# A post-norm decoder layer on one core: norms of six operations, five of them ended on VectorE, and the last down products in three parts

### What does this kernel compute?

```python
def _layernorm(x, axis=-1, eps=1e-05):
    m = jnp.mean(x, axis=axis, keepdims=True)
    v = jnp.var(x, axis=axis, keepdims=True)
    return (x - m) / jnp.sqrt(v + eps)
...
        h = jax.nn.silu(gate) * up
        return jnp.einsum('bsh,dh->bsd', h, wd)
    x = _layernorm(x + _L0_attn_ref(x, L0_attn_w_qkv, L0_attn_w_o), axis=-1)
    x = _layernorm(x + _L0_xattn_ref(x, ctx_1024, ctx_1024, ...), axis=-1)
    x = _layernorm(x + _L0_ffn_ref(x, L0_ffn_w_gate, L0_ffn_w_up, L0_ffn_w_down), axis=-1)
```

### What does the change do?

- Norms on POOL: two small operations more, which make minus the mean (`minus`) and minus the mean times the inverse deviation (`shift`); the rows are then multiplied and added to, in place of subtracted from and multiplied.
- Five norms (self-attention of sequences 1 and 15, cross-attention of 15, the last of 14 and 15) do only the inverse deviation on POOL; a step `apply` on DVE subtracts and multiplies. The output of the last two is stored in halves.
- The down products of sequences 14 and 15 become three steps `part`, one for each third of the hidden values, into a side that the scores or logits have left; the norm adds that bank to the rows, one half at a time.
- The last split of sequence 15 is done by ACT (high part) and DVE (low part) in place of POOL.
- Most of the places of the first four and the last four sequences are other numbers, and some of the general ones. `FILLED` is empty and makes no work.

```diff
...
+TAIL = (SEQS - 2, SEQS - 1)
+LOWS = ((SEQS - 1, KK - 1),)
+
+APPLIED = (("s", 1), ("s", SEQS - 1), ("c", SEQS - 1), ("y", SEQS - 2), ("y", SEQS - 1))
...
+    ("gate", "", 1): ("c", 30.75), ("up", "", 1): ("c", 31.4), ("gate", "", 2): ("c", 32.8), ("up", "", 2): ("c", 32.8), ("down", ""): ("c", 35.9),
+    ("norm", "y"): ("c", 36.4), ("low", "", 2): ("c", 25.9), ("part", "", 0): ("c", 32.9), ("part", "", 1): ("c", 27.9),
+    ("part", "", 2): ("c", 31.9), ("apply", "s"): ("s", 21.4), ("apply", "c"): ("c", 24.9), ("apply", "y"): ("c", 34.9),
 }
...
+    ("norm", "c"): {0: 22.7, 14: 24.4, 15: 22.5}, ("apply", "y"): {2: 31.9, 13: 35.9, 14: 34.5, 15: 29.5},
+    ("apply", "c"): {1: 21.9, 3: 25.9, 14: 25.4, 15: 24.4}, ("apply", "s"): {1: 22.64, 3: 23.4, 15: 23.64},
+    ("low", "", 2): {0: 27.4, 1: 26.8, 3: 28.9, 12: 27.9, 14: 27.4, 15: 26.9}, ("part", "", 0): {14: 30.4, 15: 27.0},
+    ("part", "", 1): {1: 29.9, 2: 30.9, 14: 30.55, 15: 27.1}, ("part", "", 2): {0: 31.7, 2: 31.8, 3: 31.7, 14: 30.6, 15: 27.2},
 }
...
+                if kind == "part":
+                    if i == 0:
+                        user = [s for s in EXPS if SIDE[s] == TAIL_SIDE[n]][-1]
+                        pe.wait_ge(sem["exps"], AFTER[user, "exps"])
+                    ready, value = rounded(n, i)
+                    pe.wait_ge(sem[ready], value)
+                    for m in range(TT):
+                        tok = slice(m * P, (m + 1) * P)
+                        for k in (2 * i, 2 * i + 1):
+                            for part in (h_hi, h_lo):
+                                last = nc.tensor.matmul(sides[TAIL_SIDE[n]][:, m, 0:D], part[:, k, tok], down_w[:, k, :],
+                                                        start=(k == 0 and part is h_hi), stop=(k == HK - 1 and part is h_lo))
+                        if i == KK - 1 or m == TT - 1:
+                            last.then_inc(sem["parts"], 1)
...
+                if kind == "low":
+                    act.wait_ge(sem["drained"], AFTER[("up", "", n, i), "drained"])
+                    act.wait_ge(sem["parts"], AFTER[("part", "", n - 1, i), "parts"])
+                    mine = hidden[GATE_AT["gate", "", n, i] % 2]
+                    nc.scalar.activation(h_hi[:, 2 * i:2 * i + 2, :], mine[:], ACT.Identity).then_inc(sem["high"], 1)
...
@@ -742,7 +824,27 @@
+                if kind == "low":
+                    mine = hidden[GATE_AT["gate", "", n, i] % 2]
+                    hi, lo = (t[:, 2 * i:2 * i + 2, :] for t in (h_hi, h_lo))
+                    dve.wait_ge(sem["high"], AFTER[step, "high"])
+                    nc.vector.tensor_tensor(lo, mine[:], hi.bitcast(f32), ALU.subtract).then_inc(sem["hidden_late"], 1)
+                if kind == "apply":
+                    mine, mo = rows[n % ROWS], moments[what]
+                    dve.wait_ge(sem["normed"], AFTER[("norm", what, n, 0), "normed"])
+                    for m in range(TT):
+                        nc.vector.tensor_scalar(mine[:, m, :], mine[:, m, :], mo[:, m, 0:1], rstd[:, m:m + 1],
+                                                ALU.subtract, ALU.mult).then_inc(sem["applied"], 1)
+                if kind == "norm" and what == "y" and n in TAIL:
+                    mine = rows[n % ROWS]
+                    for m in range(TT):
+                        dve.wait_ge(sem["parts"], AFTER[("part", "", n, KK - 1), "parts"] - TT + 1 + m)
+                        settle(nc.vector.scalar_tensor_tensor(out=mine[:, m, :], in0=sides[TAIL_SIDE[n]][:, m, 0:D], scalar=0.5 * QSCALE ** 3,
+                                                              in1=mine[:, m, :], op0=ALU.mult, op1=ALU.add))
+                        settle(nc.vector.bn_stats(bn[:, m, :], mine[:, m, :]))
+                    nc.vector.bn_aggr(moments[what][:, 0, :], bn[:, 0, :])
+                    nc.vector.bn_aggr(moments[what][:, 1, :], bn[:, 1, :]).then_inc(sem["stats"], 1)
+                elif kind == "norm":
...
-                if kind == "up":
+                if kind == "up" and (n, i) not in LOWS:
...
-                    if n:
+                    if n - 1 in TAIL:
+                        pool.wait_ge(sem["parts"], AFTER[("part", "", n - 1, i), "parts"])
+                    elif n:
...
@@ -806,10 +910,20 @@
                 if kind == "norm":
                     mine, mo = rows[n % ROWS], moments[what]
                     pool.wait_ge(sem["stats"], AFTER[step, "stats"])
+                    earlier = NORMS[NORMS.index(step) - 1]
+                    if NORMS.index(step) and earlier[1:3] in APPLIED:
+                        name, value = normal(earlier[1], earlier[2])
+                        pool.wait_ge(sem[name], value)
+                    if (what, n) in APPLIED:
+                        settle(nc.gpsimd.tensor_scalar(ve[:], mo[:, :, 1], EPS, None, ALU.add))
+                        nc.gpsimd.tensor_tensor(rstd[:], ve[:], half[:], ALU.pow).then_inc(sem["normed"], 1)
+                        continue
+                    nc.gpsimd.tensor_scalar(minus[:], mo[:, :, 0], -1.0, None, ALU.mult)
                     settle(nc.gpsimd.tensor_scalar(ve[:], mo[:, :, 1], EPS, None, ALU.add))
                     settle(nc.gpsimd.tensor_tensor(rstd[:], ve[:], half[:], ALU.pow))
+                    settle(nc.gpsimd.tensor_tensor(shift[:], minus[:], rstd[:], ALU.mult))
                     for m in range(TT):
-                        last = nc.gpsimd.tensor_scalar(mine[:, m, :], mine[:, m, :], mo[:, m, 0:1], rstd[:, m:m + 1], ALU.subtract, ALU.mult)
+                        last = nc.gpsimd.tensor_scalar(mine[:, m, :], mine[:, m, :], rstd[:, m:m + 1], shift[:, m:m + 1], ALU.mult, ALU.add)
                     last.then_inc(sem["normed"], 1)
                 if (kind, what) == ("transpose", "x1"):
                     mine = rows[n % ROWS]
```

More of the change, by code:

```diff
@@ L39 @@
 FILLERS = {-0.35: 10, 10.05: 4, 11.05: 4, 12.05: 4, 13.05: 4}
+TAIL = (SEQS - 2, SEQS - 1)
+LOWS = ((SEQS - 1, KK - 1),)
+APPLIED = (("s", 1), ("s", SEQS - 1), ("c", SEQS - 1), ("y", SEQS - 2), ("y", SEQS - 1))
+FILLED = {}
 LAG = 11
@@ L53, with stands @@
     ("normalise", "c", 0): ("c", 19.5), ("normalise", "c", 1): ("c", 20.51), ("turn", "c"): ("c", 21.4), ("output", "c"): ("c", 22.4),
[3 rows of a table removed]
[4 rows of a table added]
 }
 ELSEWHERE = {
[5 rows of a table removed]
[L65 to L68, removed]
[4 rows of a table removed]
-}
-LATER = {"act": {}, "dve": {"transpose": 0.62, "project": 0.62, "gate": 0.62, "up": 0.62, "value": 0.52, "maxima": 0.1}, "pool": {"up": 0.2, "split": 0.3, "transpose": 0.2}, "sp": {}}
[6 rows of a table added]
+    ("gate", "", 1): {0: 28.75, 1: 30.65, 2: 30.95, 12: 30.85, 13: 29.7, 14: 28.7, 15: 25.75},
+    ("up", "", 1): {0: 30.55, 12: 32.4, 13: 30.75, 14: 28.75, 15: 25.75}, ("gate", "", 2): {3: 33.4, 12: 32.6, 13: 31.7, 14: 29.7, 15: 25.8},
+    ("up", "", 2): {3: 33.9, 13: 31.75, 14: 29.75, 15: 25.85}, ("down", ""): {2: 35.7, 13: 32.9, 14: 30.9, 15: 25.9},
+    ("norm", "y"): {0: 36.6, 13: 32.95, 14: 33.0, 15: 28.85}, ("split", "ctx"): {0: -20, 1: -12.5, 12: -10.55, 14: -10.3, 15: -10.6},
[6 rows of a table added]
+    ("low", "", 2): {0: 27.4, 1: 26.8, 3: 28.9, 12: 27.9, 14: 27.4, 15: 26.9}, ("part", "", 0): {14: 30.4, 15: 27.0},
+    ("part", "", 1): {1: 29.9, 2: 30.9, 14: 30.55, 15: 27.1}, ("part", "", 2): {0: 31.7, 2: 31.8, 3: 31.7, 14: 30.6, 15: 27.2},
+}
+LATER = {"act": {}, "dve": {"transpose": 0.62, "project": 0.62, "gate": 0.62, "up": 0.62, "value": 0.62, "maxima": 0.1}, "pool": {"transpose": 0.3, "up": 0.3, "split": 0.3}, "sp": {}}
+def stands(place, n):
+    if place[0] == "low":
+        return (n, place[2]) in LOWS
+    if place[0] == "part":
+        return n in TAIL
+    if place[0] == "apply":
+        return (place[1], n) in APPLIED
+    return place[0] != "down" or n not in TAIL
 def schedule():
@@ L109, in schedule @@
             part = place[2] if len(place) == 3 else 0
+            if not stands(place, n):
+                continue
             put(t0 + ELSEWHERE.get(place, {}).get(n, offset), place[0], place[1], n, part)
@@ L173, in signals @@
         if what == "y":
-            out[f"stored{n % ROWS}"] = 16
+            out[f"stored{n % ROWS}"] = 32 if (what, n) in APPLIED else 16
         if what == "s":
@@ L178, in signals @@
         out["residual"] = 1
-    if kind == "up":
+    if kind == "up" and (n, i) not in LOWS:
         out["hidden"] = 1
+    if kind == "low":
+        out["high"] = out["hidden_late"] = 1
+    if kind == "part":
+        out["parts"] = 1 if i < KK - 1 else TT
+    if kind == "apply":
+        out["applied"] = TT
     if kind == "prepare":
@@ L190 @@
 NAMES = sorted({name for step in STEPS for name in signals(step)})
-RAISED_BY = {"made": "pe", "scores": "pe", "logits": "pe", "summed": "pe", "high": "act", "exps": "act", "unweighed": "act", "drained_act": "act",
-             "weight_high": "act", "drained": "dve", "row_max": "dve", "stats": "dve", "prepared": "dve", "prepared_later": "pool",
```

(44 more changed lines are left out.)

### What did one profiled run look like?

The page is one execution under the profiler, slowest core; times in us unless marked ns, Lnnn a source line. Parts: engine busy times, 40 slices in busy tenths (PEclk is TensorE's granted clock), DMA queues, the critical chain, the costliest instruction groups (busy, mean ns, idle before and its releaser), DMA issues.

```text
span 892.1 us, 19002 instructions
## 1 busy us (share of the span) xinstructions
PE 781.0 (88%) x7674; PEld 626.6 (70%) x7674; DVE 569.2 (64%) x933; ACT 404.3 (45%) x617; POOL 425.7 (48%) x524
## 2 busy tenths in 40 slices
PE   5779668899998989999999999999989989779874
PEld 5556456677786777777777778777868777556664
DVE  1526246667777777777786767777766678475452
ACT  2224422554545545454555554555534454355320
POOL 3413542136455463636373745556462647214564
PEclk9779768999999999999999999999988999799997
DMA  8975537755746475765747475746466362350000
GB/s 186 149 135 96 71 54 98 101 90 81 108 68 109 60 109 77 107 84 90 103 69 106 67 108 75 113 64 111 62 94 85 54 115 37 65 56 3 13 13 25
DMA packets 72871, 73.80 MB, mean 83 GB/s; under 512 B 8208, under 2 KB 66384, under 8 KB 72784
## 3 DMA queue, kind: packets, MB, share of 16 engines
q1 hardware_dynamic: 71920, 71.53, 52.8%
q10 hardware_dynamic: 864, 1.05, 0.5%
HBM read 17.43 MB, written 4.19 MB: 24 GB/s over the span
## 4 chain that ended last, share of the span: by engine, by line
PE 65%; DVE 17%; POOL 8%; issue 3%; ACT 2%; DMA 2%; SPq 2%; POOLq 0%; DVEq 0%
PE general L409 17%; DVE row_max L697 10%; PE general L565 9%; PE summed L518 8%; PE general L575 6%; PE score L473 4%; PE logit L500 4%; PE score L486 4%; POOL rows L812 4%; PE score L475 4%; PE general L534 3%; PE score L477 2%; DMA stack_ks<-p_lo 2%; POOL probs L794 1%; DVE p_lo L680 1%
## 5 line engine op out<-in xcount | busy, mean ns | idle before, releaser
L697 DVE TENSOR_REDUCE row_max<-score 128x4 f32<-128x1024 f32 (+1 forms) x251 | 274.1, 1092 | 148.5 <-PE score L486 93.9
L635 ACT ACTIVATE probs<-logit 128x768 f32<-128x768 f32 (+1 forms) x250 | 228.9, 916 | 178.9 <-PE logit L500 177.1
L794 POOL TENSOR_SCALAR_AFFINE_SELECT probs<-probs 128x512 f32<-128x512 f32 x128 | 81.2, 640 | 142.9 <-ACT probs L635 142.6
L565 PE MATMUL general<-t_hi_x,gate_up 128*128 128x256 f32 x384 | 97.2, 292 | 2.4 <-DVE t_lo_x L671 2.1
L565 PE MATMUL general<-t_lo_x,gate_up 128*128 128x256 f32 x384 | 92.8, 281 | 0.0
L628 ACT COPY o_un<-summed 128x256 f32<-128x256 f32 x128 | 47.7, 373 | 76.2 <-PE summed L518 74.8
L565 PEld LDWEIGHTS general<-t_hi_x,gate_up 128*128 128x128 f32 x384 | 73.4, 191 | 4.3 <-DVE t_lo_x L671 2.3
L809 POOL TENSOR_SCALAR ve<-moments_s 128x2 f32<-128x2 f32 x16 | 3.8, 235 | 152.2 <-DVE moments_s L751 152.2
L565 PEld LDWEIGHTS general<-t_lo_x,gate_up 128*128 128x128 f32 x384 | 73.6, 192 | 0.0
L409 PE MATMUL general<-t_hi_x,w_hi 128*128 128x256 f32 x192 | 60.9, 317 | 13.1 <-POOL t_lo_x L779 11.7
L473 PE MATMUL score<-stack_kc,stack_qc 48*128 48x256 f32 x448 | 57.8, 337 | 12.8 <-DVE row_max L697 9.3
(11 more groups left out here) (130 smaller groups left out, 1966.6 us busy)
## 6 DMA issues: line engine op xcount, KB each, us to landing
stack_qs<-p_hi SPq DMA_DIRECT2D x66, 128.0 KB, 4.2
stack_ks<-p_hi SPq DMA_DIRECT2D x66, 128.0 KB, 4.2
stack_qc<-p_hi SPq DMA_DIRECT2D x60, 128.0 KB, 4.2
stack_kc<-p_hi SPq DMA_DIRECT2D x60, 128.0 KB, 4.1
stack_qs<-p_lo SPq DMA_DIRECT2D x34, 128.0 KB, 5.2
stack_ks<-p_lo SPq DMA_DIRECT2D x34, 128.0 KB, 5.3
landed_ctx<-ctxt_dram SPq DMA_DIRECT2D x16, 256.0 KB, 4.5
rows<-x_dram SPq DMA_DIRECT2D x16, 256.0 KB, 5.3
```

What stands on the lines that cost most here:

```text
L565: last = nc.tensor.matmul(two(bank)[:, c, :], gate_up[:, int(kind == "up"), k, h * P:(h + 1) * P], part[:, k, :], start=(k == 0 and part i ...
L635: nc.scalar.activation(probs[:, PAIR_AT[step], :, 0:width], sides[SIDE[step]][:, :, 0:width], ACT.Exp, scale=CROSS_SCALE if what == "c" el ...
L697: nc.vector.tensor_reduce(dst, src, AX, ALU.max, negate=True).then_inc(sem["row_max"], 1)
L794: nc.gpsimd.affine_select(out=blocks, in_=blocks, compare_op=ALU.is_ge, fill=0.0, base=0, pattern=[[0, 2], [0, 2], [1, P]], channel_multip ...
```

### How fast was the old version?

| what | before |
|---|---|
| median of 3 runs | 892.62 us (890.35 to 896.49) |
| the profiled execution | 893.86 us, span 892.1 us |
| PE busy | 781.0 us (88% of the span) |
| DVE busy | 569.2 us (64%) |
| POOL busy | 425.7 us (48%) |
| ACT busy | 404.3 us (45%) |

### What was expected?

PE was taken to limit the middle, with little to win; in the last 32 us PE and POOL wait for each other. There 6.6 us, perhaps 1 and about 3 made 10 to 11 us: 882 us predicted, between 872 and 892.

### Faster or slower?

The kernel now needs 3.4% less time.

The median fell from 891.54 us (890.35 to 896.49, 4 runs) to 861.26 us (857.09 to 867.61, 4 runs). The ratio is 0.9656, with a 95% interval from 0.9584 to 0.9728: about 3.4% faster, 30 us by the medians. The profiled execution of after took 857.09 us, the fastest of its four, and that of before 893.86 us, above its median; so the two traces lie 36.7 us apart, and stretches read from them overstate the gain.

A forecast was written before the change was run, and what follows sets the result against it.

The forecast's parts named there:

- new places were expected to give little: Middle: 43 norms that change on POOL and new places have at most some 7 us per 150 us; little expected.
- a stretch of the middle: Middle of the kernel, PE busy 142.73 of 150 us: at most some 7 us to give back.
- way to the other side: 43 norms: if one in three shows its 1.4 us, 20 us come back, about 902 us; slower by over 1%: 0.07.
- the middle gains a little: 43 norms on POOL: if multiply-and-add is instead faster, the middle gains a little; no size given.
- 6.6 us were summed for the last sequence: End of the kernel: 2.1 us from splits, 2.9 from the down product, 1.6 from the norm's end.
- Splits one after the other on POOL: End: POOL's two splits take 3.8 us; ACT and DVE split the last third in at most 1.7, 2.1 us saved.
- the matmuls behind them: End: 24 matmuls in 4.38 us; only a third of the down product stays behind, 1.5 us, 2.9 saved.
- the end of the norm: Last norm after the statistics: POOL takes 2.45 us, DVE about 0.85 us, 1.6 us saved.
- The extra 1 us for adding and statistics by halves: End: adding and statistics by halves under the matmuls, worth perhaps 1 us beyond the 6.6 us.
- the 3 us expected of these alone: Sequence 14's down product and norm, with two norms of sequence 15 that DVE ends: about 3 us, by estimate.

### Why the prediction missed

The prediction was 882 us (872 to 892). It was right that the kernel would be faster; the time, 861.26 us, lies below the range, since the gain is about three times what was summed.

**The cause of the outcome.** The kernel is 30 us faster by three parts that nearly add up. New places alone gave 12.5 us (889.38 to 876.92 us), the work at the ends gave 10.1 to 10.6 us (taken out of the changed kernel it cost 10.6), and the cheaper form of the norm 3.8 us on the kernel before and 5.1 to 5.5 us on the new places. That is 26 to 29 us; the median of before moved between 889.4 and 891.5 us from one set of runs to the next, which is about what is left. Places and work at the ends are the two large parts; which is larger the runs do not show, as runs of one kernel lie 5 to 13 us apart.

**The step that failed: new places were expected to give little and had no term in the sum.** The prediction priced them by a stretch of the middle, where PE is busy 95% of the time and at most some 7 us of 150 can be won. There it was right: new places alone left the 450 us of the middle at 450.5. But the tables move the first four and the last four sequences, apart from five small general shifts and the lags of the engines, and those lie where PE idled 45 of the first 190 us and 35 of the last 152 us. New places for sequences 0 to 3 alone made the kernel 0.5% faster, for 12 to 15 alone 0.8%, and all of them 12.5 us. The page of before showed the room: PE busy in 5 to 9 tenths of each of the first seven slices.

**The form of the norm was priced only as a risk.** The prediction's way to the other side had multiply-and-add at the old price and two small operations up to 0.72 us each, which gave 902 us; cheaper was left as "the middle gains a little". The trace shows 555 ns for a half of a norm against 1,226, and 0.2 us for each small operation. The middle did gain little, 3.7 us of 450 with the form alone. So that direction was right, and the term, 4 to 5 us of the whole, was left out of the sum.

**The tail was right in its sum, in part by luck.** 6.6 us were summed for the last sequence. From the start of its first split on POOL to the end of the span it took 892.1 - 873.4 = 18.7 us before and 855.4 - 843.3 = 12.1 us after: 6.6 us. Splits one after the other on POOL went from 6.2 to 3.9 us (2.3; 2.1 predicted), the matmuls behind them from 4.38 to 1.83 us (2.55; 2.9 predicted), and the end of the norm from 2.45 us to two DVE operations in 0.73 us (1.7; 1.6 predicted). But the path was another. The prediction let the split on ACT and DVE come last, with a third of the down product behind it; in the trace of the changed kernel PE still waits for POOL's second split, and two thirds, 16 of 24 matmuls, stand behind that, of which the last 4 run beside the first operation of the norm. They were short because all ran at a granted clock of 1.00 (2.4 GHz), where before the first half of the 24 ran at 0.50 (1.2 GHz), after PE had waited 3.5 us. By an estimate from the two paces, 0.21 and 0.12 us from one matmul to the next, the low clock was about 1.2 of the 2.55 us. The extra 1 us for adding and statistics by halves did not come: from the first addition to the end of the statistics it took 1.8 us before and 2.1 us after, as the two halves are added in 0.42 us each in place of 0.69 us for both, one operation behind the other.

With sequence 14 and the two norms of sequence 15 the prediction came to 10 to 11 us, and taking the work at the ends out cost 10.6 us; no run measured the 3 us expected of these alone. That figure holds one thing not counted on: the self-attention norm of sequence 1, which DVE now ends in 0.75 us where POOL took 2.44 us with PE waiting; PE's wait there fell from 5.6 to 3.8 us.

**What the low clock did.** The matmuls are the same, yet PE was busy 17 us less. Over the first 1,186 matmuls (190.0 us before, 177.5 us after) the granted clock rose from 0.85 to 0.90 and over the last 1,056 (152.1 and 134.9 us) from 0.90 to 0.95, while PE's idle time fell from 45 to 41 us and from 35 to 23 us. The prediction took the clock as given. The waits are the steadier part: with new places alone PE's idle time in the two stretches fell by 10.7 us and its busy time by 2.4 us. The clock also moves between executions of one kernel, and the time with it: before took 884.47 us at a mean of 0.960 and 895.64 us at 0.945, the changed kernel 857.09 us at 0.970 and 867.61 us at 0.957. At 0.958 three runs of before took 885.8 to 886.8 us, so 18 to 19 us of the gain are there at a like clock, by one run of the changed kernel. Whether the higher clock of the rest follows from the fewer waits stays open; no run held one of the two fixed.

### What carries over to other kernels?

Read the room for a reordering from the stretches that it touches, not from the longest one: here new places gave nothing in the middle, which was at its limit, and 12.5 us at the two ends, so a table of busy and idle time by stage, cut at equal work, is the first thing to make. The Trainium skill, Perfetto Trace Analysis, in Optimization Strategy, says to find the gaps of the engine one optimises for, within the stretch of interest, and what it waits for there; the trace agrees, with 45 and 35 us of idle time of PE in the first 190 and the last 152 us. Compare the traces of single executions with care: one kernel's runs lay up to 13 us apart here, and the granted clock moved with the time. An engine's share of the chain is not what can be won on it: the cheaper form of the norm cut POOL from 8% to 3% of the chain, some 45 us, and the time fell by 4 us, since PE's own work took the place (65% to 70%). Try the same arithmetic in another form on GpSimd before moving it away: here it took less than half the time.

### What did the runs show of the hardware?

On GpSimd, subtracting one scalar of each partition and multiplying by another takes a mean of 1,226 ns for 128 x 256 elements, and multiplying and adding 555 ns, within 1% in every run that had either form. GpSimd does a pair of the subtract-and-multiply halves in 2.44 us, VectorE in 0.73 to 0.75 us in four of the five norms. The Trainium skill, GPSIMD Engine Reference, in Engine selection, has one-input operations on GpSimd at about line rate and two-input ones about two times slower than on VectorE; here subtract-and-multiply, with one tensor as its input, is 3.3 times slower than on VectorE (2.44 against 0.73 to 0.75 us), so the measurement decides; a pair of the multiply-and-add form on GpSimd, 2 x 0.555 us, is 1.5 times VectorE's time for subtract-and-multiply.

The small product of two 128 x 2 tiles took 195 ns and the power 719 ns: a small operation on GpSimd is not priced by its size alone.
